# A wide-and-deep recommender forward pass: dense split in place, block 0 reordered, ten crossed tiles

**Trace summary.** One profiled execution on the slowest core, in us unless ns is written; L12 is line 12 of the kernel. 1 busy time (PEld: TensorE's weight loads), 2 busy tenths in 40 slices (PEclk: granted clock), 3 DMA queues, 4 the chain that ended last, 5 costly groups with the idle time before them and its releaser, 6 DMA issues.

```text
span 126.5 us, 1867 instructions
## 1 busy us (share of the span) xinstructions
PE 119.8 (95%) x635; PEld 91.3 (72%) x635; DVE 83.0 (66%) x195; ACT 57.4 (45%) x100; POOL 103.0 (81%) x143
## 2 busy tenths in 40 slices
PE   6979997988999999999999999999999999999991
PEld 2553885564788887688788885888789885798891
DVE  2695994996999904578699404975999604128442
ACT  3599786528858025152735051336472061305230
POOL 6488887888988888888889889988898888888500
PEclk9999999999999999999999999999999999999999
DMA  3947676778931232323232232210000000000000
GB/s 114 357 30 233 184 178 80 77 138 297 321 28 17 18 28 23 22 18 22 19 22 24 21 25 17 21 11 0 0 3 6 0 0 0 0 6 0 0 0 3
DMA packets 5985, 7.48 MB, mean 59 GB/s; under 512 B 2691, under 2 KB 3875, under 8 KB 5976
## 3 DMA queue, kind: packets, MB, share of 16 engines
q0 software_dynamic: 2304, 1.61, 18.2%
q1 hardware_dynamic: 3240, 5.03, 11.5%
q10 hardware_dynamic: 432, 0.72, 1.5%
HBM read 7.17 MB, written 0.19 MB: 58 GB/s over the span
## 4 chain that ended last, share of the span: by engine, by line
PE 82%; DMA 7%; ACT 6%; DVE 2%; issue 1%; SPq 1%; DVEq 0%
PE l_ps L813 16%; PE l_ps L815 15%; PE l_ps L814 15%; PE io_ps L749 11%; PE io_ps L807 7%; PE l_ps L877 4%; DMA dense_stack<-dense_dram 4%; PE io_ps L762 3%; PE l_ps L843 3%; PE deep_ps L870 3%; DMA dense_dram<-dense_parts 3%; PE io_ps L782 3%; ACT idx_bc L369 2%; ACT xt_hi L381 1%; PE l_ps L894 1%
## 5 line engine op out<-in xcount | busy, mean ns | idle before, releaser
L523 DVE TENSOR_SCALAR onehot<-idx_bc,row_id 128x512 fp32r<-128x512 f16 x76 | 40.2, 594 | 3.7 <-PE io_ps L770 2.7
L339 POOL DMA_INDIRECT x_pair<-in_rows_dram,idx_gather x32 | 35.2, 1101 | 8.1 <-issue 6.2
L357 POOL DMA_INDIRECT cross<-in_wc_dram,idx_cross x24 | 23.0, 960 | 3.9 <-issue 3.9
L813 PE MATMUL l_ps<-xt_hi,w_hi 128*128 128x512 f32 x64 | 25.8, 403 | 0.5 <-DVE xt_lo L543 0.5
L332 POOL MEMSET pause_sb<- 128x320 f32 x59 | 25.7, 436 | 0.0
L815 PE MATMUL l_ps<-xt_hi,w_lo 128*128 128x512 f32 x64 | 25.1, 392 | 0.0
L814 PE MATMUL l_ps<-xt_lo,w_hi 128*128 128x512 f32 x64 | 25.0, 391 | 0.0
L749 PE MATMUL io_ps<-onehot,table_hl 128*128 128x512 f32 x76 | 20.9, 406 | 0.1
L543 DVE TENSOR_TENSOR xt_lo<-io_ps,xt_hi 128x512 fp32r<-128x512 f32 (+1 forms) x8 | 5.5, 687 | 23.3 <-ACT xt_hi L394 23.3
L381 ACT CAST xt_hi<-io_ps 64x512 fp32r<-64x512 f32 x20 | 11.6, 579 | 19.7 <-PE io_ps L749 19.4
L347 POOL DMA_INDIRECT x_two<-in_rows_dram,idx_gather x16 | 17.1, 1066 | 3.2 <-issue 3.2
(11 more groups left out here) (92 smaller groups left out, 140.3 us busy)
## 6 DMA issues: line engine op xcount, KB each, us to landing
idx_bc<-idx_dram SPq DMA_DIRECT2D x3, 640.0 KB, 6.6
table<-in_wc_rows_dram SPq DMA_DIRECT2D x1, 564.0 KB, 4.6
w_sb<-in_w_dram ACTq DMA_DIRECT2D x2, 256.0 KB, 4.4
x_pair<-in_rows_dram,idx_gather POOLq DMA_INDIRECT x32, 3.6
w_sb<-in_w_dram SPq DMA_DIRECT2D x2, 256.0 KB, 3.5
w_sb<-in_w_dram SPq DMA_DIRECT2D x1, 512.0 KB, 4.5
dense_stack<-dense_dram SPq DMA_DIRECT2D x3, 156.0 KB
table<-in_small_dram SPq DMA_DIRECT2D x1, 416.0 KB, 3.9
```

Of the source, the lines that this page charges most:

```text
L339: nc.gpsimd.indirect_dma_start(out=x_pair[:, t, g * ROW:(g + 1) * ROW], out_offset=None, in_=big[g], in_offset=bass.IndirectOffsetOnAxis(a ...
L357: nc.gpsimd.indirect_dma_start(out=cross[:, c, t:t + 1], out_offset=None, in_=wc[c], in_offset=bass.IndirectOffsetOnAxis(ap=idx_cross[:, c ...
L523: nc.vector.tensor_scalar(onehot[:, CHUNK0[i] + c, :], idx_bc[:, b % (BLOCKS - 1), i, :], row_id[:, c:c + 1], None, ALU.is_equal).then_inc ...
L813: nc.tensor.matmul(dst, w_hi, a_hi, start=start, stop=False)
```

**Old kernel.**

| | before |
|---|---|
| median of 3 runs (lowest to highest) | 130.45 us (127.45 to 130.94) |
| profiled execution: its time, its span | 128.27 us, 126.5 us |
| PE, PEld busy | 119.8 us (95%), 91.3 us (72%) |
| DVE, ACT, POOL busy | 83.0 us (66%), 57.4 us (45%), 103.0 us (81%) |
| chain that ended last, by engine | PE 82%, DMA 7%, ACT 6%, DVE 2% |

**Computes.**

```python
wide = dense @ Wd_wide
for si, wi in zip(S, w):
    wide = wide + wi[si]
wide = wide + wc0[S[3] * VOCABS[4] + S[4]]
wide = wide + wc1[S[5] * VOCABS[6] + S[6]]
deep_in = jnp.concatenate([dense @ Wd_deep] + [Ei[si] for Ei, si in zip(E, S)], axis=1)
h = jax.nn.relu(deep_in @ W1)      # W1: 576 x 512
h = jax.nn.relu(h @ W2)            # W2: 512 x 256
deep = h @ W3
return bias + deep + wide
```

**Patch.** Four things. Block 0 gathers field 2 ahead of fields 0 and 1, and its layer 1 takes the pairs in the order 2, 3, 1, dense, 0 instead of 2, 3, 0, dense, 1. The dense features are laid out by the host as 13 rows at partitions 0, 32 and 64, and split in place into high and low fp32r parts, one block at a time; their wide part moves from TensorE to VectorE. The indices of block 0 are spread into PSUM banks that later layers use, outside `IO_ORDER`. The first crossed field has ten tiles on TensorE, placed in other stages, and filler matmuls are fewer.

```diff
-W1_ORDER = [2, 3, 0, 1]
+W1_ORDER = [2, 3, 1, 0]
-NROWS = SPLIT * SPLIT * ND
+DENSE_AT = [0, 32, 64]
+NROWS = DENSE_AT[-1] + ND
-BUSY = [4, 5]
+BUSY = 2
-XTILES = 8
+XTILES = 10
-CROSSED = {(1, 0): [0], (1, 1): [1], (2, 0): [2], (2, 1): [3], (3, 0): [4, 5], (3, 1): [6, 7]}
+CROSSED = {(1, 0): [0, 1], (1, 1): [2, 3], (2, 0): [4], (2, 1): [5], (3, 0): [6, 7], (3, 1): [8, 9]}
+        spread_ps = [l1_ps[0], l1_ps[1], l1_ps[2], last_ps, l1_ps[3]]
...
-            sp.dma_start(dense_dram.rearrange("s k (b n) -> (k b) s n", b=DFOLD), dense_parts[:])\
-              .then_inc(dense_stored, 16)
-            sp.wait_ge(dense_stored, 16)
-            for b in range(SPLIT):
-                r = b * SPLIT * ND
-                sp.dma_start(dense_stack[r:r + SPLIT * ND, :], dense_dram.rearrange("s k n -> (s k) n"))\
-                  .then_inc(dense_stacked, 16)
+            dense_block(1)
...
+                for fields in ([(2,), (0, 1)] if b == 0 else [(0, 1), (2,)]):
...
+            def dense_high(b):
...
+                nc.scalar.copy(dense_hl[:, b % 2, :], dense_x[:, b % 2, :]).then_inc(dense_rounded, 1)
...
                 if b == 0:
+                    for q in range(len(XGROUPS)):
+                        copy_row(q)
                     act.wait_ge(cross_table_loaded, 16)
                     nc.scalar.copy(cross_hl[:, 0], cross_table).then_inc(cross_high, 1)
                 relu2(b, 0)
                 if b + 1 < BLOCKS:
+                    dense_high(b + 1)
...
+            def dense_low(b):
...
+                nc.vector.tensor_tensor(dense_hl[low, b % 2, :], dense_x[low, b % 2, :],
+                                        dense_hl[low, b % 2, :].bitcast(f32), ALU.subtract).then_inc(dense_split, 1)
...
             for b in range(BLOCKS):
+                if b + 1 < BLOCKS:
+                    take_tiles(b, 1)
                 for m in range(M1):
                     relu_lo(b, m)
-                if b + 1 < BLOCKS:
-                    take_tiles(b, 1)
+                next_rows(b, 1)
                 if b == 0:
+                    build_onehot(1, 3)
+                    dense_sum()
...
-                    nc.tensor.matmul(l1_ps[m][:], wdense_stack[:, m * P:(m + 1) * P],
-                                     dense_stack[:, b * BLOCK:(b + 1) * BLOCK], start=False, stop=False)
+                    nc.tensor.matmul(l1_ps[m][:], wdense_hl[:, m * P:(m + 1) * P], dense_hl[:, b % 2, :],
+                                     start=False, stop=False)
...
+            keep_busy(BUSY, io_ps[1])
             look_up(0, 0)
             look_up(0, 1)
-            keep_busy(BUSY[0])
             pe.wait_ge(wd_loaded, 32)
             pe.wait_ge(row_index_ready, 1)
             nc.tensor.matmul(l2_ps[0:NROWS, :], wd_rep[:], w1d_sb[:], start=True, stop=True).then_inc(wdense_done, 1)
-            keep_busy(BUSY[1])
+            layer1(0, 2)
             look_up(0, 2)
             look_up(0, 3)
-            layer1(0, 2)
+            turn(0, 1)
+            look_up(0, 4)
             layer1(0, 3)
+            look_up_wide(0)
+            layer1(0, 1)
+            look_up(1, 0)
+            dense(0)
             turn(0, 0)
-            look_up(0, 4)
-            look_up_wide(0)
+            look_up(1, 1)
             layer1(0, 0)
-            look_up(1, 0)
             spread_row(0)
-            dense(0)
-            for q in range(1, len(XGROUPS)):
-                spread_row(q)
-            turn(0, 1)
...
-            look_up(1, 1)
-            layer1(0, 1)
+            spread_row(1)
             for b in range(BLOCKS - 1):
                 layer2(b, 0)
+                if b == 0:
+                    for q in range(2, len(XGROUPS)):
+                        spread_row(q)
```

More of the change, by code:

```diff
@@ L54 @@
 XCHUNKS = -(-XROWS // P)
-XTILES = 8
+XTILES = 10
 XGROUPS = [range(t, min(t + BT, XTILES)) for t in range(0, XTILES, BT)]
 ROUND = 1.5 * 2.0 ** 23
[L60 to L63, removed]
-CROSSED = {(1, 0): [0], (1, 1): [1], (2, 0): [2], (2, 1): [3], (3, 0): [4, 5], (3, 1): [6, 7]}
+IO_ORDER = [("look", 0, i) for i in range(4)] + [("turn", 0, 1), ("look", 0, 4), ("wide", 0, 0)]
+IO_ORDER += [("look", 1, 0), ("turn", 0, 0), ("look", 1, 1)]
+IO_ORDER += [("spread_row", q, 0) for q in range(len(XGROUPS))]
+CROSSED = {(1, 0): [0, 1], (1, 1): [2, 3], (2, 0): [4], (2, 1): [5], (3, 0): [6, 7], (3, 1): [8, 9]}
 def crossed(b, half):
@@ L83 @@
 IO_BANKS = 2
-ACT_OPS = {"spread": 1, "look": 2, "wide": 1, "turn": 1, "spread_row": 1, "crossed": 0}
-DVE_OPS = {"spread": 0, "look": 0, "wide": 0, "turn": 1, "spread_row": 0, "crossed": 1}
+ACT_OPS = {"look": 2, "wide": 1, "turn": 1, "spread_row": 1, "crossed": 0}
+DVE_OPS = {"look": 0, "wide": 0, "turn": 1, "spread_row": 0, "crossed": 1}
 def act_count(k):
@@ L148, in program @@
         taken = sb("taken", [P, XPAD], f32)
-        dense_sb = sb("dense_sb", [ND * DFOLD, BATCH // DFOLD], f32)
-        dense_parts = sb("dense_parts", [ND * DFOLD, SPLIT, BATCH // DFOLD], bf16)
-        dense_stack = sb("dense_stack", [NROWS, BATCH], bf16)
+        dense_prod = taken[:, 0:TILES * ND].rearrange("p (t k) -> p t k", k=ND)
+        dense_x = sb("dense_x", [NROWS, 2, BLOCK], f32)
+        dense_hl = sb("dense_hl", [NROWS, 2, BLOCK], f32r)
+        dense_s = sb("dense_s", [P, TILES, ND], f32)
+        wd_bc = sb("wd_bc", [P, ND], f32)
         wd_rep = sb("wd_rep", [D, NROWS], f32)
-        take_rest = sb("take_rest", [NROWS, SPLIT - 1], f32)
+        wdense_hl = sb("wdense_hl", [NROWS, H1], f32r)
         w1d_sb = sb("w1d_sb", [D, H1], f32)
-        wdense = sb("wdense", [NROWS, H1 + 1], f32)
-        wdense_parts = sb("wdense_parts", [NROWS, SPLIT - 1, H1 + 1], bf16)
-        wdense_stack = sb("wdense_stack", [NROWS, H1 + WCOLS], bf16)
         w1_sb = sb("w1_sb", [P, KB, H1], f32)
@@ L182, in program @@
         cross = sb("cross", [P, NX, TILES], f32)
+        wide_dense = sb("wide_dense", [P, TILES], f32)
         wide_bias = sb("wide_bias", [P, TILES], f32)
@@ L189, in program @@
         l2_ps = pb("l2_ps", [P, BLOCK])
-        deep_ps = pb("deep_ps", [P, 2, TILES])
+        last_ps = pb("last_ps", [P, BLOCK])
+        deep_ps = last_ps[:, 0:TILES]
+        spread_ps = [l1_ps[0], l1_ps[1], l1_ps[2], last_ps, l1_ps[3]]
         index_loaded = sem("index_loaded")
@@ L195, in program @@
         cross_table_loaded = sem("cross_table_loaded")
-        dense_loaded = sem("dense_loaded")
+        dense_loaded = [sem(f"dense_loaded{b}") for b in range(BLOCKS)]
+        dense_s_loaded = sem("dense_s_loaded")
         wd_loaded = sem("wd_loaded")
@@ L220, in program @@
         index_spread = [sem(f"index_spread{b}") for b in range(BLOCKS)]
-        wdense_done, wdense_copied = sem("wdense_done"), sem("wdense_copied")
+        index_turned, index_copied = sem("index_turned"), sem("index_copied")
+        wdense_done, wdense_rounded, wdense_split = sem("wdense_done"), sem("wdense_rounded"), sem("wdense_split")
         table_high, table_low = sem("table_high"), sem("table_low")
         look_w_zeroed, look_w_ready = sem("look_w_zeroed"), sem("look_w_ready")
[L224 to L228, removed]
+        dense_rounded, dense_split = sem("dense_rounded"), sem("dense_split")
         w1_high, w1_low = sem("w1_high"), sem("w1_low")
@@ L267, in _, with dense_block @@
             sp.dma_start(table[:, CA:], small[:, CA:]).then_inc(table_loaded[1], 16)
-            sp.dma_start(look_w[:], small_w).then_inc(look_w_loaded, 16)
             sp.dma_start(wd_rep[:], wd_rep_t).then_inc(wd_loaded, 16)
             sp.dma_start(w1d_sb[:], w1[0:D, :]).then_inc(wd_loaded, 16)
-            sp.dma_start(dense_sb[:], dense_t.rearrange("k (b n) -> (k b) n", b=DFOLD)).then_inc(dense_loaded, 16)
+            sp.dma_start(look_w[:], small_w).then_inc(look_w_loaded, 16)
+            def dense_block(b):
+                sp.dma_start(dense_x[:, b % 2, :], dense_x_in[:, b * BLOCK:(b + 1) * BLOCK]).then_inc(dense_loaded[b], 16)
+            dense_block(0)
             sp.wait_ge(row_index_ready, 1)
             sp.dma_start(idx_dram.rearrange("b f (s p) -> (b f s) p", p=P), row_idx[:]).then_inc(row_index_stored, 16)
-            sp.dma_start(wdense[:, H1:H1 + 1], wd_wide).then_inc(wide_weight_loaded, 16)
-            for g in (0, 1):
+            for g in (1, 0):
                 sp.dma_start(w1_sb[:, g, :], w1[D + g * P:D + (g + 1) * P, :]).then_inc(w1_loaded[g], 16)
@@ L286, in _ @@
             sp.dma_start(bias_sb[:], bias.to_broadcast([P, 1])).then_inc(bias_loaded, 16)
+            sp.dma_start(dense_s[:], dense_s_in).then_inc(dense_s_loaded, 16)
+            sp.dma_start(wd_bc[:], wd_wide.to_broadcast([P, ND])).then_inc(wide_weight_loaded, 16)
             sp.wait_ge(index_spread[1], 16)
@@ L308, in _ @@
                 spread_block(b)
+            for b in range(2, BLOCKS):
+                sp.wait_ge(dense_split, b - 1)
+                dense_block(b)
             sp.wait_ge(result_ready, 1)
@@ L336, in _ @@
             for b in range(BLOCKS):
```

(173 more changed lines are left out.)

31 lines of the change are left out of this document (3 added, 28 removed).

**Predicted.** TensorE was taken to set the end from about 14 us on. Block 0 -2.6, tiles +2.1, third row spread +0.2, wide-dense matmuls -0.7 and block 1 waits +0.7 gave -0.3 us: 130.1 us, range 127.0 to 132.0.

**After the run.** The edit cost 2.8% of the run time.

| | before | after |
|---|---|---|
| median of 10 runs (lowest to highest) | 128.19 us (127.41 to 130.94) | 131.38 us (130.87 to 133.52) |
| ratio to before, 95% interval | 1 | 1.0277 (1.0234 to 1.0320) |
| profiled execution: its time, its span | 128.27 us, 126.5 us | 131.13 us, 129.3 us |
| PE, DVE busy in the profile | 119.8, 83.0 us | 120.9, 86.5 us |

The changed kernel is slower by 2.8%. Further runs of the kernel before put its median at 128.19 us, under the 130.45 us of the first three. The ratio leaves out runs that came in a slower state (for the changed kernel the two at 133.44 and 133.52 us, at a granted clock of 0.981), so it is a little higher than the quotient of the medians.

The account below looks back on a forecast made before the run.

Parts of the forecast that it names:

- Block 0: First block on TensorE: despite new waits, the start of layer 2 moves from 34.75 to near 32.2 us, -2.6 us.
- the expected waits: Block 0: first product for ScalarE's copies, field 2's transpose for a bank ScalarE frees, fields 0 and 1's for the twelfth gather.
- The tiles' own time: Later blocks on TensorE: two more crossed tiles cost 1.04 us each, +2.1 us.
- The wait in block 1: Block 1: ScalarE waits for a row spread behind layer 2, look-up 4 for VectorE's take; +0.7 us, from 0.3 to 1.5.
- The wide-dense matmuls: Later blocks: three of them leave TensorE, about -0.7 us, by the 1.02 us of block 0's four dense matmuls.

**Why the prediction was wrong.**

The forecast was 130.1 us and about unchanged; the kernel became 2.8% slower, 131.38 us against 128.19 us (ratio 1.0277, 1.0234 to 1.0320). That 131.38 us lies inside the range given, 127.0 to 132.0 us, is luck: the range stood on 130.45 us for the kernel before, and from its later median of 128.19 us the same sum of -0.3 us gives 127.9 us.

**The main cause** is the two crossed tiles added on TensorE, with their places. With the tiles alone put back to eight in the old places, the changed kernel fell from 131.38 to 126.62 us, 0.9903 of the kernel before (0.9874 to 0.9933). So all the rest of the change is worth about 1%, and the tiles turn that into a loss. Put into the kernel before, without the rest of the change, the same ten tiles took 131.45 us (1.0271, 1.0182 to 1.0359): they lose there too, but only 2.88 us by the start of the last matmuls, 0.78 us of it ahead of layer 2, and with no wait in block 1. In the changed kernel their price in the trace is 4.75 us, since there they bring waits as well. It adds up from parts (4.74 us): 2.06 us of matmuls for two tiles, 0.14 us for a third row spread, 1.96 us for two waits in the first half of block 1, and 0.58 us for a wait behind the pair in its second half.

**Block 0: right in its size.** The start of layer 2 was put near 32.2 us and came at 32.35 us, from 34.75 us. Two of the expected waits were there: for ScalarE's copies, 0.29 us ahead of the first product and 1.13 us ahead of field 2's transpose. The third wasn't: the transpose of fields 0 and 1 waited for no gather, and what is left is 0.70 us for VectorE ahead of the last product, 0.47 us in the kernel before. Which move in block 0 (field 2 first, the dense split in place, less filler) earned how much wasn't tried.

**The tiles' own time: right.** At 1.04 us each, +2.1 us; two tiles took 2.06 us where one had taken 1.04 us.

**The wait in block 1: the step that failed most.** The forecast named both causes, the row copy behind layer 2 and the bank held until VectorE's take (its read of a tile's result), but took 0.7 us with an upper end of 1.5 us. The waits measured about 2.5 us: some 0.7 us ahead of the first tile and 1.25 us ahead of look-up 4 (by the starts of the pieces of work; the idle time shown is 0.46 and 1.03 us), and 0.58 us behind the second pair (0.34 us shown as idle), which wasn't foreseen at all. The chain was not followed far enough. ScalarE reached the copy of the third row spread and waited 1.84 us there, and the crossed table's high part behind it began at 35.79 us; the low part, row one-hots, eight one-hots and takes on VectorE all shifted with it. With that one copy put behind the high part, the high part began at 33.32 us, both waits of the first half went, and the time fell to 129.31 us. The wait behind the second pair stayed. There VectorE reached the take behind five one-hots of 2.52 us; with the ten tiles put into the kernel before, they took 2.05 us and there was no such wait. The Trainium skill says under "Engine vs sequencer instructions" in "PSUM — Partial Sum Buffer" that the queues of ScalarE, VectorE and GpSimd are strict first-in, first-out. The trace agrees: work with its data ready stood behind a copy that waited 1.84 us.

**The wide-dense matmuls: wrong.** They were to give back 0.7 us and gave nothing: the wide stage of block 1 took 1.24 us with the extra matmul and 1.25 us without. The price had been taken from full-width matmuls; this stage writes 32 columns at a time, cycling through four strips. Nineteen matmuls fill three strips five deep and the fourth four deep, so the twentieth would fill a gap; the equal times fit that, and no other count was run. In the kernel before, block 0 already had the stage without that matmul, and it took 1.25 us there too (from 22.78 to 24.03 us). The Trainium skill, "TensorEngine Tiling (Array Packing)", section "Tiling Modes", has four independent 128×32 tiles that can run matmuls in parallel. The trace agrees: 19 matmuls of 512 columns take 1.25 us, where four dense ones alone take 1.03 us.

**Missing from the sum: dense in fp32r.** The dense matmuls were taken as unchanged. Four went from 0.89 to 1.03 us a block, +0.4 us over blocks 1 to 3; their weight loads went from 112 to 189 ns on average, but that these are the cause wasn't tried.

From the trace: -2.40 (block 0) + 2.06 (tiles) + 0.14 (row spread) + 2.54 (waits) + 0.43 (dense) + 0 (wide) = +2.77 us, against +2.83 us in the start of the last matmuls.

**What to carry to other kernels.**

- On an engine that runs its instructions in order, look for every wait that a change puts ahead of work that doesn't need it, and follow that delay to the last consumer: 1.84 us of idle time on ScalarE, which is busy 44% of the span, cost TensorE 1.96 us.
- Behind two results in a row through a two-bank ring, the next user of the ring needs the first result's reader to be done; check whether that reader stands behind other work, and whether anything long lies between the pair and the next user. A pair with layer 2 behind it cost no wait once the table came early. A pair with a look-up right behind it had 0.34 to 0.54 us of idle time where the reader came behind 2.52 to 2.72 us of one-hots, and none where these took 2.05 us.
- A change of several parts is worth splitting when its parts act on different stages: here the rest of the change gained 1%, and the crossed tiles lost nearly 4% on top of it (126.62 to 131.38 us) but 2.7% on the kernel before. The parts don't add up: the third row copy held back the crossed table only where both were together.

**What the runs showed of the hardware.**

- Removing one of 20 narrow (32-column) matmuls from a packed stage changed nothing (1.24 against 1.25 us).
- An fp32r weight load of 128 columns took 189 ns and a bf16 one 112 ns, and a group of four matmuls with such loads, behind eight one-column ones, took 1.03 against 0.89 us.
- GpSimd's indirect gathers of 128 rows took from 0.94 to 3.08 us of engine time each in the first 30 us of the changed kernel. Why is left open.
- Five one-hots of the same shape took VectorE 2.05 us in one kernel and 2.52 to 2.72 us in others, and in all of these the look-up behind the pair of tiles started 0.09 to 0.11 us after the take that freed its bank had ended.
